# A transformer layer on eight cores: where the key and value weight items stand in the query phase, and which engine takes the mean off the second column block

**Trace summary.** The page is one execution under the profiler, slowest core; times in us unless marked ns, Lnnn a source line. Parts: engine busy times, 40 slices in busy tenths (PEclk is TensorE's granted clock), DMA queues, the critical chain, the costliest instruction groups (busy, mean ns, idle before and its releaser), DMA issues.

```text
span 4024.8 us, 55661 instructions; the slowest of 8 cores (4005.4 to 4024.8 us)
## 1 busy us (share of the span) xinstructions
PE 3756.4 (93%) x18538; PEld 1851.7 (46%) x18538; DVE 2398.2 (60%) x3304; ACT 1870.7 (46%) x2812; POOL 323.8 (8%) x140
## 2 busy tenths in 40 slices
PE   5989999999779999999998699999999999878999
PEld 2434444444335555555555244444444444323444
DVE  6554334442068888888886247646666666597432
ACT  2332334333248888878888124244444444312221
POOL 1110121211000000000000000000000000153000
PEclk9999999999989999999999899999999999889999
DMA  7574687886554353443332656435556565577553
GB/s 220 179 245 141 212 272 233 261 260 200 175 187 132 114 173 114 131 153 125 123 121 85 213 191 206 167 114 193 188 192 192 189 193 187 185 272 253 182 192 126
DMA packets 238599, 733.67 MB, mean 182 GB/s; under 512 B 86000, under 2 KB 119024, under 8 KB 177392
## 3 DMA queue, kind: packets, MB, share of 16 engines
q1 hardware_dynamic: 208368, 545.56, 42.5%
q10 hardware_dynamic: 29952, 184.56, 13.4%
HBM read 646.15 MB, written 83.89 MB: 181 GB/s over the span
## 4 chain that ended last, share of the span: by engine, by line
PE 81%; DVE 5%; ACT 4%; issue 3%; DMA 3%; DVEq 2%; SPq 1%; ACTq 0%; POOL 0%; POOLq 0%
PE fb L1069 22%; PE fb L1411 6%; PE tp L633 6%; PE pb L309 5%; PE pb L310 5%; PE pb L311 5%; PE pb L314 3%; PE pb L316 3%; PE pb L315 3%; PE fb L1026 3%; PE fb L1027 2%; PE fb L1029 2%; PE sp L621 2%; PE sp L623 2%; PE sp L622 2%
## 5 line engine op out<-in xcount | busy, mean ns | idle before, releaser
L1109 ACT ACTIVATE sg<-wf,wsml 128x2048 bf16<-128x2048 f32 x192 | 382.4, 1992 | 377.3 <-DVE wd L1180 163.1
L693 DVE TENSOR_TENSOR ptl<-tp,pth 128x512 bf16<-128x512 f32 x576 | 396.8, 689 | 180.1 <-ACT pth L749 175.4
L1069 PE MATMUL fb<-xqt,wgq 128*128 128x512 bf16 x2048 | 464.9, 380 | 0.4 <-ACT xqt L1124 0.4
L1069 PE MATMUL fb<-xqt,wuq 128*128 128x512 bf16 x2048 | 462.9, 379 | 0.0
L741 ACT ACTIVATE s_ring<-s_ring,nb 128x512 f32<-128x512 f32 x576 | 418.0, 726 | 32.0 <-ACT ab L106 29.3
L749 ACT CAST pth<-tp 128x512 bf16<-128x512 f32 x576 | 334.0, 580 | 147.7 <-PE tp L633 144.7
L633 PE MATMUL tp<-identf_s,s_ring 128*128 128x128 f32 x2304 | 351.3, 275 | 46.1 <-DVE ptl L693 45.4
L633 PEld LDWEIGHTS tp<-identf_s,s_ring 128*128 128x128 f32 x2304 | 279.5, 141 | 187.8 <-issue 103.4
L687 DVE TENSOR_SCALAR_CACHE_REDUCE s_ring<-sp,cm 128x512 f32<-128x512 f32 x448 | 332.1, 744 | 7.0 <-PE sp L623 4.6
L1069 PEld LDWEIGHTS fb<-xqt,wgq 128*128 128x128 bf16 x2048 | 200.9, 98 | 243.2 <-issue 3.3
L1069 PEld LDWEIGHTS fb<-xqt,wuq 128*128 128x128 bf16 x2048 | 200.3, 98 | 241.7
(11 more groups left out here) (170 smaller groups left out, 6870.8 us busy)
## 6 DMA issues: line engine op xcount, KB each, us to landing
wf<-wg ACTq DMA_DIRECT2D x64, 1024.0 KB, 7.5
wf<-wg SPq DMA_DIRECT2D x64, 1024.0 KB, 6.6
wf<-wu SPq DMA_DIRECT2D x64, 1024.0 KB, 6.5
wf<-wd_blocks SPq DMA_DIRECT2D x64, 1024.0 KB, 6.3
ab<-wu ACTq DMA_DIRECT2D x48, 1024.0 KB, 5.0
av<-wd_blocks SPq DMA_DIRECT2D x96, 512.0 KB, 4.0
xt<-x_cols SPq DMA_DIRECT2D x38, 1024.0 KB, 9.5
wf<-wq SPq DMA_DIRECT2D x32, 1024.0 KB, 6.5
```

What stands on the lines that cost most here:

```text
L693: VE.tensor_tensor(pt[1][:, c], tp[e % 2][:, :], pt[0][:, c], op=OP.subtract).then_inc(a_lo, 1)
L1069: t = TE.matmul(out, w[:, k * 512 + it * 128:k * 512 + (it + 1) * 128], xt[:, k * 512:(k + 1) * 512], start=(k == 0), stop=(k == KCH - 1))
L1109: SE.activation(sg3[:, (e % 2) * 2048:(e % 2 + 1) * 2048], slot_ap(m), AF.Sign, bias=half, scale=1.0).then_inc(it_act, 1)
```

**Starting point.**

| | before |
|---|---|
| time, median of three runs | 4043.82 us (4029.96 to 4588.89) |
| time of the profiled execution | 4026.49 us |
| span of its slowest core (core 5) | 4024.8 us |
| spans of the eight cores | 4005.4 to 4024.8 us |
| mean granted TensorE clock by core | 0.976 to 0.980 |
| PE busy | 3756.4 us (93%) |
| DVE busy | 2398.2 us (60%) |
| ACT busy | 1870.7 us (46%) |
| POOL (GpSimd) busy | 323.8 us (8%) |
| HBM traffic | 181 GB/s over the span |

**Computes.**

```python
x = x + attention(layernorm(x), wq, wk, wv, wo)     # x: 2 x 4096 x 2048 f32
x = x + ffn(layernorm(x), w_gate, w_up, w_down)

def layernorm(x):                                   # eps = 1e-5
    return (x - mean(x)) / sqrt(var(x) + eps)
# attention: 16 query heads, 4 key/value heads, head size 128, causal softmax
q = (x @ wq).reshape(b, t, 16, 128)                 # wq: 2048 x 2048
k = (x @ wk).reshape(b, t, 4, 128)                  # wk, wv: 2048 x 512
v = (x @ wv).reshape(b, t, 4, 128)
# ffn: weights and activations quantised, silu(gate) * up, then down (hidden size 8192)
```

**Modification.** The eight weight items of keys and values follow the query items of groups 6, 10, 14, 17, 21, 24, 26 and 28, one each, where they followed those of groups 13 to 20. At the start, DVE subtracts the mean from column blocks 0 and 1, reading the mean from PSUM; before, it did so for block 0 alone, reading the copy in SBUF, and GpSimd did block 1. GpSimd begins with block 2. The semaphore counts are moved by one accordingly.

```diff
--- before.py
+++ after.py
@@ -170,20 +170,21 @@
         o_st = [sem(f"o_st{i}") for i in range(2)]
 
 
+        kv_with = (6, 10, 14, 17, 21, 24, 26, 28)
         items = []
         item_of_q = {}
         for gq in range(32):
             item_of_q[gq] = len(items)
             items.append(("q", gq))
-            if 13 <= gq < 21:
-                items.append(("kv", gq - 13))
+            if gq in kv_with:
+                items.append(("kv", kv_with.index(gq)))
         kv_items_done = max(i for i, x in enumerate(items) if x[0] == "kv") + 1
 
         def items_for(gq):
             if gq >= 32:
                 return []
             i = item_of_q[gq]
-            return [i, i + 1] if 13 <= gq < 21 else [i]
+            return [i, i + 1] if gq in kv_with else [i]
 
         def item_dst(i, x):
             kind, n = items[i]
@@ -340,7 +341,7 @@
             def mean_copy(ci):
                 SE.wait_ge(m_turned, 4 * (ci + 1))
                 if ci >= 1:
-                    SE.wait_ge(y_sub, 4 * ci - 1)
+                    SE.wait_ge(y_sub, 4 * ci - 2)
                 SE.copy(mean_b[:, :], mb[ci % 2][:, :]).then_inc(m_copied, 1)
 
             def block_hi(n):
@@ -413,19 +414,20 @@
                 VE.wait_ge(ln_std, j + 1)
                 VE.reciprocal(rst[:, j:j + 1], std[:, j:j + 1]).then_inc(ln_rst, 1)
 
-            def first_sub():
-                VE.wait_ge(t_in[0], 16)
-                VE.wait_ge(m_copied, 1)
-                x = by_token(block_src(0))
-                VE.tensor_tensor(x, x, mean_b[:, :].unsqueeze(1).to_broadcast([128, 4, 512]),
+            def first_sub(n):
+                VE.wait_ge(t_in[n], 16)
+                if n == 0:
+                    VE.wait_ge(m_copied, 1)
+                x = by_token(block_src(n))
+                VE.tensor_tensor(x, x, mb[0][:, :].unsqueeze(1).to_broadcast([128, 4, 512]),
                                  op=OP.subtract).then_inc(y_first, 1)
 
             def block_mul(n):
                 ci = n // 4
-                if n == 0:
-                    VE.wait_ge(y_first, 1)
+                if n < 2:
+                    VE.wait_ge(y_first, n + 1)
                 else:
-                    VE.wait_ge(y_sub, n)
+                    VE.wait_ge(y_sub, n - 1)
                 if n % 4 == 0:
                     VE.wait_ge(m_turned, 4 * (ci + 1))
                 x = by_token(block_src(n))
@@ -445,9 +447,10 @@
             VE.memset(eps_s[:, :], EPS).then_inc(s_eps, 1)
             for j in range(4):
                 stats(j)
-            first_sub()
+            first_sub(0)
             block_mul(0)
             weight_lo(0)
+            first_sub(1)
             block_lo(0)
             block_mul(1)
             block_mul(2)
@@ -469,13 +472,13 @@
                                  op=OP.subtract).then_inc(p_lo, 1)
 
         def gpsimd():
-            for n in range(1, 4 * NCI):
+            for n in range(2, 4 * NCI):
                 ci = n // 4
                 if n in (2, 3):
                     GP.wait_ge(tf_in[n - 2], 16)
                 else:
                     GP.wait_ge(t_in[n % 2], 16 * (n // 2 if n >= 4 else 1))
-                if n % 4 == 0 or n == 1:
+                if n % 4 == 0 or n == 2:
                     GP.wait_ge(m_copied, ci + 1)
                 x = by_token(block_src(n))
                 GP.tensor_tensor(x, x, mean_b[:, :].unsqueeze(1).to_broadcast([128, 4, 512]),
```

**Forecast.** The prediction took TensorE to bound the query phase, with 25 to 38 us lost between 180 and 320 us to a load-queue loop. About 4034 us less 34 us gave 4000 us, range 3978 to 4026.

**Effect.** The kernel now needs 1.0% less time.

| | before | after |
|---|---|---|
| median of all runs (4 each) | 4072.40 us (4029.96 to 4588.89) | 4057.88 us (3994.61 to 4274.84) |
| time of the profiled execution | 4026.49 us | 3996.03 us |
| span of its slowest core | 4024.8 us (core 5) | 3994.3 us (core 4) |
| spans of the eight cores | 4005.4 to 4024.8 us | 3981.9 to 3994.3 us |
| mean granted TensorE clock by core | 0.976 to 0.980 | 0.979 to 0.982 |

The ratio of the times is 0.9896, with a 95% interval of 0.9867 to 0.9925: the kernel became about 1% faster.

What follows compares the result with a forecast made beforehand.

Steps and rivals of the forecast that it cites:

- about 4034 us less 34 us: Whole kernel: the forecast's sum, a base time less the expected gain, giving 4000 us.
- The saving, "34 us": Query phase and start: 27 to 36 us of the loss back from spreading, 0 to 4 us from the start.
- 24.87 us of idle TensorE: Query phase, 180 to 320 us: TensorE busy for only 115.13 of 140 us, the rest idle.
- up to 13 us of lost clock: Query phase, 180 to 320 us: mean TensorE clock of 0.91, estimated as 0.09 x 140 us.
- this loop: Query phase: key or value load waits for a slot, delaying row tile and DVE; round 16.4 us, TensorE needs 10.3.
- The strongest rivals: Query phase, stated with the experiments: 3 MB per group exceeds DMA, or two weight items overload DVE and ACT; no chance given.
- The items at heads 14 and 17 may keep a few microseconds.: Query phase: these weight items still share groups with row tiles, so a few microseconds of loss may stay.
- The items beside column blocks (heads 6, 10, 21): Query phase: they push DVE late, each of eight costs TensorE some 7 us, 56 against 34 gained; 4056 us, no separate chance.
- Row tiles go out a whole group before use.: Query phase load queue: spread items need a slot emptied about a group earlier, so row tiles are issued that early.
- The start, "0 to 4 us": Kernel start: DVE takes the second block's mean (about 2.3 us), GpSimd has two subtractions left; gain 0 to 4 us.

**Why the prediction held in its mechanism and missed its range.**

- **The time.** The forecast was 4000 us, in a range of 3978 to 4026; the median of all runs is 4057.88 us. The step that failed is the base of the sum, "about 4034 us less 34 us". No row gives 4034: it lies between the profiled execution before (4026.49 us) and the median of three runs (4043.82 us), and the sum has no term for long runs that enter a median. The four runs of the changed kernel took 3994.61, 3996.03, 4119.72 and 4274.84 us, so the median lies halfway between the second and the third; the median of the kernel before became 4072.40 us in the same way, 38 us above the base. Why these runs are longer stays open. The two short ones are 4 to 5 us below 4000.
- **The saving, "34 us".** Its size was right. Measured by the ratio it is 1.04% (0.75% to 1.33%), some 42 us with an interval of 30 to 54. That rests on two runs before, 4029.96 and 4043.82 us; against three others on the chip of the experiments (4027.5 to 4029.9 us) it is about 34 us. At the end of the query phase, where the first matmul with key weights starts, it is 36.4 us on the last core and 32.2 us in the mean of the eight. Between the two medians of all runs there are only 14.5 us.
- **What bounds the stretch.** The forecast read 24.87 us of idle TensorE and up to 13 us of lost clock between 180 and 320 us. Both went: after the change TensorE waits for nothing there and the granted clock is 1.00, with 139.32 of 140 us busy. The clock was worth less than the bound. With the places alone changed, core 5 ended the query phase at 380.1 us in place of 413.9, 33.8 us earlier; 24.9 us of that were waits for query weights, which leaves about 9 us for the clock (an estimate across two executions).
- **The main cause.** The forecast named a row tile held up in the one load queue behind a key or value load that waits for a staging slot. That is shown for most of the loss, and it is the main cause of the gain. With the items left packed and only the row tile issued ahead of them, the ratio is 0.9940 (0.9918 to 0.9963), the query phase ends at 382 to 388 us in place of 406 to 414 (four cores), and DVE's wait for row tiles falls from between 22.0 and 29.7 us to at most 0.2 us. The changed places alone give 0.9924 (0.9895 to 0.9953). The forecast laid the whole loss to this loop, and that is too much: of the 24.9 us that TensorE waited on the slowest core, 18.0 us belong to it; 6.9 us come later, where a column block, itself issued behind such a load, meets two weight items and a residue of 6.00 us beside GpSimd; which of these made it was not separated. With the row tile issued first, up to 4.8 us of that stayed; with the places changed, none.
- **The strongest rivals.** Three megabytes per group (one head, 10.3 us of matmuls) could have been too much for the DMA, and two weight items a group too much for DVE and ACT. The kernel with the row tile issued first kept both in the same groups and lost most of the stall (its waits for query weights are 1.5 to 5.2 us in place of 16.2 to 24.9), so neither is the main cause. Nor is the packing as such: eight consecutive items moved to heads 20 to 27, away from the row tiles, ended the query phase at 385.6 to 388.3 us on four cores. Spreading was worth 5 to 8 us more than moving.
- **"The items at heads 14 and 17 may keep a few microseconds."** They did not: no wait for query weights is left. The items beside column blocks (heads 6, 10, 21), by which the time could have become slower, cost nothing either; DVE's residues there still take up to 6.60 us, within the slack of a group that has one extra item.
- **"Row tiles go out a whole group before use."** In size this was wrong, as a group's matmuls last 10.3 us: a tile goes out about 7 us before use (188.06 and 194.87 us), because after the weight load they wait for DVE to release the tile before. It is nearly enough: DVE still waits 1.5 to 4.4 us for row tiles in all, by core, and TensorE not at all.
- **The start, "0 to 4 us".** It is 3.5 us: with the places alone the query phase ended at 380.4 us in the mean, with both parts at 376.9 us, and the first matmul moved from 41.3 to 37.8 us. The gain comes from a GpSimd that starts later (31.28 us in place of 27.34) and so stands less in DVE's way: DVE's first weight residue takes 2.28 us in place of 5.87, and the next one 4.41 in place of 6.58, which pays for the added subtraction of 2.28 us. Whether the mean had to come from PSUM for this was not tried.
- **Given back.** The rest of the kernel is 3.2 us longer in the mean of the cores (3611.8 against 3608.6 us), with differences from -3.3 to +8.7 us by core. That is not clear of the scatter: the whole span of core 4 alone lies between 3982.8 and 3994.3 us in four runs of the changed kernel.

**What to carry to other kernels.**

A queue that issues loads in program order is also a queue of their waits: a load that waits for a staging slot holds up every load behind it (here for up to 15.8 us), however early those could have gone. So before spreading or deepening anything, look at what stands behind the load that waits; putting the urgent tile ahead of it recovered most of the loss here (query phase ended at 382 to 388 us in place of 406 to 414), without moving any work. When work must be packed, keep it out of the groups that also carry a tile needed in the very next group.

**What the runs showed of the hardware.**

The stall made the cores unlike each other: the query phase ended over a spread of 9.6 us before and 1.3 us after, and the times compared, 4027 to 4044 us before, lie within 2 us after.

DVE's subtraction of two SBUF operands took 2.28 us alone and up to 6.60 us where it met a GpSimd subtraction, while an operation with one operand in PSUM stayed at 2.27 to 2.29 us beside it. The kernel before, on core 5, GpSimd and then DVE:

```profile
27.34 4.50 POOL L481 TENSOR_TENSOR xt<-xt,mean_b 128x2048 f32<-128x2048 f32 x1 [26.64 <-DMA xt<-x_cols]
31.80 13.09 POOL L481 TENSOR_TENSOR xt_first<-xt_first,mean_b 128x2048 f32<-128x2048 f32 x2
```

```profile
28.12 5.87 DVE L442 TENSOR_TENSOR wql<-wf,wqh 128x2048 bf16<-128x2048 f32 x1
42.61 2.27 DVE L432 TENSOR_TENSOR xt_first<-xt_first,rb 128x2048 f32<-128x2048 f32 x1
```

DVE's subtraction began inside GpSimd's first and ended at 33.99 us, 2.15 us after that one was over (31.84 us). GpSimd's next two then took 13.09 us together, 6.5 us each in the mean in place of 4.50. Both fit two engines of which each stands until the other's operation is done, so that DVE's lasts at most about 4.50 + 2.28 us. The multiplication at 42.61 us, with rb in PSUM, ran at full pace beside GpSimd. The Trainium skill, "SBUF — State Buffer", section "Who interferes with whom", states that a DVE instruction with two SBUF inputs contends with a GpSimd instruction that reads SBUF, and that one with at most one SBUF input, outside the two-port modes, does not. This case's trace agrees: beside GpSimd 5.87 us with two SBUF inputs, 2.27 us with one.
